# A masked depthwise convolution with taps from a pooled network: another order of the repeated loads, and of the work at the change of batch

### What is the reference?

```python
b, c, h, w = x.shape
pooled = x.mean(axis=(2, 3))
t = pooled @ w1.T
t = gamma * (t - running_mean) * jax.lax.rsqrt(running_var + EPS) + beta
t = jax.nn.relu(t)
wt = t @ w2.T + b2
wt = wt.reshape(b * DIM, 1, K, K) * jnp.tile(MASK, (b, 1, 1, 1))
out = jax.lax.conv_general_dilated(x.reshape(1, b * c, h, w), wt, window_strides=(1, 1), padding=((1, 1), (1, 1)),
                                   feature_group_count=b * DIM, dimension_numbers=('NCHW', 'OIHW', 'NCHW'))
out = out + jnp.tile(bias, (b,))[None, :, None, None]
```

### Which lines change?

- The last 8 of the 27 repeated loads of a batch come between the kept loads, one behind every second of them.
- The sums of the last two kept tiles go to a tile of their own and from there straight to PE as two more columns of the hidden layer; DVE reduces the others earlier, behind its first tap of tile 47, and no longer waits for these two. The `sums` tile is cleared at the start.
- After tile 47 PE makes only the four taps of group 0 (`net_taps(b, 0)`); the other eight follow the first tile of the batch, and ACT copies them one tile later.
- PE runs matmuls whose result nothing reads (`keep_warm`) before the sums come, behind the hidden layer and behind group 0's taps. They write to `conv_ps[0]`.
- The first tile of a group waits for its diagonal matrices one by one.

```diff
--- before.py
+++ after.py
@@ -43,6 +43,7 @@
 PASS = 6
 OUT = 3
 BUSY = TPB - LEAD
+MIXED = 8
 BANK = 512
 HI = 64
 KH = GPB * TAPS // 2
@@ -64,8 +65,14 @@
     before += [("pass", 1, m) for m in range(LEAD)]
     for b in range(B):
         if b < B - 1:
-            todo = [("pass", b + 1, m) for m in range(LEAD, OTHERS)] + [("again", b, j) for j in range(OTHERS)]
-            todo += [("keep", b + 1, r) for r in range(KEEP)]
+            todo = [("pass", b + 1, m) for m in range(LEAD, OTHERS)]
+            todo += [("again", b, j) for j in range(OTHERS - MIXED)]
+
+            late = [("again", b, j) for j in range(OTHERS - MIXED, OTHERS)]
+            for r in range(KEEP):
+                todo.append(("keep", b + 1, r))
+                if r % 2:
+                    todo += late[r // 2:r // 2 + 1]
             for i in range(BUSY):
                 at[b * TPB + i] += todo[len(todo) * i // BUSY:len(todo) * (i + 1) // BUSY]
             nxt = [("pass", b + 2, m) if b + 2 < B else ("again", b + 1, m) for m in range(LEAD)]
@@ -80,6 +87,7 @@
 BEFORE, LOADS = steps()
 LAG = 2
 LATE = 3
+LATEST = 2
 
 
 def slot_of(load):
@@ -140,6 +148,8 @@
         bias_sb = sb("bias_sb", [P, GPB])
         sums = sb("sums", [P, GPB, TPG])
         group_sums = sb("group_sums", [P, GPB])
+
+        late_sums = sb("late_sums", [P, LATEST])
         taps = sb("taps", [P, 2, GPB * TAPS])
         bn = sb("bn", [HI + HID, 8])
         h_sb = sb("h_sb", [HI + HID + 1, 1])
@@ -279,6 +289,7 @@
         def _(gp):
             gp.memset(halo[:, :], 0.0).then_inc(cleared, 1)
             gp.memset(bn[:, :], 1.0).then_inc(cleared, 1)
+            gp.memset(sums[:, :, :], 0.0).then_inc(cleared, 1)
             gp.memset(h_sb[:, :], 1.0).then_inc(ones_set, 1)
             for gg in range(B * GPB):
 
@@ -304,8 +315,10 @@
                 i = KEEP + m if kind == "pass" else m
                 act.wait_ge(landed[s], lands)
 
-                act.activation(slot(s), slot(s), ACT.Copy, accum_out=sums[:, i // TPG, i % TPG:i % TPG + 1])\
-                   .then_inc(pooled, 1)
+                to = sums[:, i // TPG, i % TPG:i % TPG + 1]
+                if KEEP - LATEST <= i < KEEP:
+                    to = late_sums[:, i - KEEP + LATEST:i - KEEP + LATEST + 1]
+                act.activation(slot(s), slot(s), ACT.Copy, accum_out=to).then_inc(pooled, 1)
 
             def store(n):
                 i = n % TPG
@@ -340,6 +353,7 @@
                 act.activation(rows(o, 0, ROWS, 1, W), rows(xt(n), 0, ROWS, 0, W - 1), ACT.Identity, scale=tap(n, 3),
                                bias=bias_sb[:, g:g + 1]).then_inc(started, 1)
 
+            act.wait_ge(cleared, 3)
             first = BEFORE[:TPB]
             for what in first[:LEAD]:
                 pool(what)
@@ -356,11 +370,11 @@
             for n in range(NT):
                 b, i = n // TPB, n % TPB
                 last_of_batch = i == TPB - 1
-                if i == 0:
+                if not last_of_batch:
+                    start(n + 1)
+                if i == 1:
                     set_taps(b, 1)
                     set_taps(b, 2)
-                if not last_of_batch:
-                    start(n + 1)
                 for what in POOLS[n]:
                     pool(what)
                 if last_of_batch and n < NT - 1:
@@ -376,27 +390,44 @@
             def mm(out_ap, lhsT, rhs, start, stop):
                 return nc.tensor.matmul(out_ap, lhsT, rhs, start=start, stop=stop)
 
+            def keep_warm(ps, count):
+
+                for _ in range(count):
+                    mm(ps[0:HID, 0:GPB * HID], w1_sb[:, 0, :], w1_sb[:, :, :], True, True)
+
+            def net_taps(b, part):
+                first, end = PARTS[part]
+                lo = first // KH * HI
+                pe.wait_ge(h_set, 2 * b + (2 if lo else 1))
+                if b:
+                    pe.wait_ge(taps_set, TAPS_SET * (b - 1) + part + 1)
+                for k in range(first, end):
+                    last = mm(taps_ps[part][:, k - first:k - first + 1], w2_sb[lo:lo + HID + 1, k % KH, :],
+                              h_sb[lo:lo + HID + 1, :], True, True)
+                last.then_inc(taps_full, 1)
+
             def net(b):
+
+                if b:
+                    pe.wait_ge(done, b * TPB - 1)
+                    keep_warm(conv_ps[0], 8)
                 pe.wait_ge(summed, b + 1)
+                late_group = (KEEP - 1) // TPG
+                cols = [(g, group_sums[:, g:g + 1]) for g in range(GPB)]
+                cols += [(late_group, late_sums[:, k:k + 1]) for k in range(LATEST)]
                 for lo in (0, HI):
-                    for g in range(GPB):
-                        last = mm(hid_ps[lo:lo + HID, 0:1], w1_sb[:, g, :], group_sums[:, g:g + 1],
-                                  g == 0, g == GPB - 1)
+                    for k, (g, v) in enumerate(cols):
+                        if k == GPB:
+                            pe.wait_ge(pooled, (b + 1) * TPB)
+                        last = mm(hid_ps[lo:lo + HID, 0:1], w1_sb[:, g, :], v, k == 0, k == len(cols) - 1)
                 last.then_inc(hid_full, 1)
-                for part, (first, end) in enumerate(PARTS):
-                    lo = first // KH * HI
-                    pe.wait_ge(h_set, 2 * b + (2 if lo else 1))
-                    if b:
-                        pe.wait_ge(taps_set, TAPS_SET * (b - 1) + part + 1)
-                    for k in range(first, end):
-                        last = mm(taps_ps[part][:, k - first:k - first + 1], w2_sb[lo:lo + HID + 1, k % KH, :],
-                                  h_sb[lo:lo + HID + 1, :], True, True)
-                    last.then_inc(taps_full, 1)
+                keep_warm(conv_ps[0], 2)
+                net_taps(b, 0)
+                keep_warm(conv_ps[0], 6)
 
             pe.wait_ge(const_in, CONSTS)
             pe.wait_ge(pooled, TPB - 5)
-            for _ in range(16):
-                mm(hid_ps[0:HID, 0:GPB * HID], w1_sb[:, 0, :], w1_sb[:, :, :], True, True)
+            keep_warm(conv_ps[0], 16)
             net(0)
 
             for n in range(NT):
@@ -416,6 +447,8 @@
 
                     nr = xr.shape[1] // W
                     for k in ks:
+                        if t == 0 and r == 0:
+                            pe.wait_ge(mats_built, 3 * gg + k + 1)
                         if k == 0:
                             last = mm(ps[:, r * W:(r + nr) * W], d[0], xr, True, False)
                         elif k == 1:
@@ -424,8 +457,6 @@
                             last = mm(rows(ps, r, r + nr, 0, W - 1), d[2], rows(xr, 0, nr, 1, W), False, True)
                     return last
 
-                if t == 0:
-                    pe.wait_ge(mats_built, 3 * gg + 3)
                 if up is not None:
 
                     taps_above(0, up, (0, 1, 2)).then_inc(edge_done, 1)
@@ -438,6 +469,9 @@
                     taps_above(2, x_n[:, W:3 * W], (0,)).then_inc(first_tap_done, 1)
                     taps_above(0, slots[:, lo:lo + 2 * W], (1, 2)).then_inc(edge_done, 1)
                     taps_above(2, x_n[:, W:3 * W], (1, 2)).then_inc(ps_full, 1)
+                if i == 0:
+                    net_taps(b, 1)
+                    net_taps(b, 2)
                 if i == TPB - 1 and n < NT - 1:
                     net(b + 1)
         @block.vector
@@ -465,7 +499,8 @@
             V.tensor_scalar(GAMMA, GAMMA, 1.0 / (H * W), None, ALU.mult).then_inc(bn_set, 1)
 
             def sum_groups(b):
-                dve.wait_ge(pooled, (b + 1) * TPB)
+
+                dve.wait_ge(pooled, (b + 1) * TPB - LATEST)
                 V.tensor_reduce(group_sums[:, :], sums[:, :, :], mybir.AxisListType.X, ALU.add).then_inc(summed, 1)
 
             def add_tap(o, xr, n, k):
@@ -476,12 +511,12 @@
                 ob, ps, x_n = out_buf(n), conv_ps[n % 2], xt(n)
                 dve.wait_ge(started, n + 1)
                 add_tap(ob[:, AF:], x_n[:, AF - W:FREE - W], n, 1).then_inc(b_tap1, 1)
+                if n % TPB == TPB - 1 and n < NT - 1:
+                    sum_groups(n // TPB + 1)
                 dve.wait_ge(b_tap1, n + 1)
                 add_tap(rows(ob, RA, ROWS, 1, W), rows(x_n, RA - 1, ROWS - 1, 0, W - 1), n, 0).then_inc(b_tap0, 1)
                 dve.wait_ge(b_tap0, n + 1)
                 add_tap(rows(ob, RA, ROWS, 0, W - 1), rows(x_n, RA - 1, ROWS - 1, 1, W), n, 2).then_inc(b_done, 1)
-                if n % TPB == TPB - 1 and n < NT - 1:
-                    sum_groups(n // TPB + 1)
                 dve.wait_ge(ps_full, n + 1)
                 V.tensor_tensor(ob[:, 0:AF], ob[:, 0:AF], ps[:, :], ALU.add).then_inc(done, 1)
```

### What did one profiled run look like?

How to read it: one execution, slowest core, us unless ns; L and a number is a source line. 1 busy time by engine, 2 the same in 40 slices (tenths; PEclk the granted TensorE clock), 3 DMA queues, 4 the chain that set the end, 5 groups by cost and what they waited for, 6 DMA issues and landing times.

```text
span 1346.6 us, 8077 instructions
## 1 busy us (share of the span) xinstructions
PE 1067.7 (79%) x2576; PEld 488.6 (36%) x2576; DVE 953.7 (71%) x782; ACT 794.9 (59%) x791; POOL 22.8 (2%) x43
## 2 busy tenths in 40 slices
PE   0003978878599898978599898888769989999998
PEld 0003533333244533433244443333234454444443
DVE  0000777765599777776498876776579978999998
ACT  6887778522677777823377767843267753344443
POOL 0000000000000000000000000000000000000000
PEclk9999999999799899999799899998989989999999
DMA  8999899999999999999999999999999979998555
GB/s 357 422 417 406 325 424 423 416 424 425 386 397 400 371 423 424 423 425 424 424 378 388 380 390 422 424 425 425 425 378 390 386 301 378 375 399 343 205 207 218
DMA packets 100429, 517.61 MB, mean 384 GB/s; under 512 B 11842, under 2 KB 12738, under 8 KB 61988
## 3 DMA queue, kind: packets, MB, share of 16 engines
q1 hardware_dynamic: 45092, 315.76, 58.1%
q10 hardware_dynamic: 55296, 201.35, 36.9%
HBM read 315.74 MB, written 201.33 MB: 384 GB/s over the span
## 4 chain that ended last, share of the span: by engine, by line
DMA 56%; PE 19%; DVE 12%; ACT 8%; SPq 2%; issue 2%; ACTq 1%
DMA out_dram<-outs 42%; PE conv_ps L377 18%; DMA slots<-x_dram 14%; DVE outs L472 9%; ACT outs L340 5%; DVE outs L486 3%; SPq L245 2%; ACT slots L307 2%; PE taps_ps L377 1%; ACT outs L339 1%; ACTq L313 0%; PE hid_ps L377 0%; ACTq L316 0%; ACT h_sb L322 0%; ACTq L335 0%
## 5 line engine op out<-in xcount | busy, mean ns | idle before, releaser
L377 PE MATMUL conv_ps<-slots,mats 128*128 128x510 f32 (+3 forms) x2328 | 1018.6, 596 | 128.4 <-DVE outs L486 127.9
L472 DVE SCALAR_TENSOR_TENSOR outs<-slots,taps,outs 128x1020 f32<-128x1020 f32 (+1 forms) x576 | 738.2, 1282 | 247.0 <-ACT outs L340 233.0
L377 PEld LDWEIGHTS conv_ps<-slots,mats 128*128 128x128 f32 x2328 | 447.1, 195 | 694.3 <-issue 687.1
L307 ACT ACTIVATE slots<-slots 128x2048 f32<-128x2048 f32 x192 | 364.4, 1898 | 67.8 <-DMA slots<-x_dram 67.8
L340 ACT ACTIVATE outs<-slots,bias_sb,taps 128x2040 f32<-128x2040 f32 x192 | 398.0, 2073 | 0.3
L339 ACT ACTIVATE outs<-bias_sb 128x8 f32<-128x8 f32 x192 | 41.4, 215 | 460.6 <-DMA out_dram<-outs 379.1
L486 DVE TENSOR_TENSOR outs<-outs,conv_ps 128x1024 f32<-128x1024 f32 x192 | 233.1, 1214 | 15.1 <-PE conv_ps L377 13.7
L377 PE MATMUL hid_ps<-w_sb 128*48 128x144 f32 x32 | 6.6, 395 | 116.9 <-ACT slots L307 116.9
L469 DVE TENSOR_REDUCE group_sums<-sums 128x3 f32<-128x48 f32 x4 | 0.8, 198 | 112.2 <-ACT slots L307 112.2
L377 PEld LDWEIGHTS hid_ps<-w_sb 128*48 128x48 f32 x32 | 5.6, 179 | 117.7 <-issue 116.9
L295 POOL TENSOR_SCALAR_AFFINE_SELECT mats<-taps 128x128 f32<-128x128 f32 x36 | 22.2, 638 | 1234.4 <-PE conv_ps L377 801.5
(11 more groups left out here) (18 smaller groups left out, 3.8 us busy)
## 6 DMA issues: line engine op xcount, KB each, us to landing
slots<-x_dram SPq DMA_DIRECT2D x300, 1024.0 KB, 9.8
out_dram<-outs ACTq DMA_DIRECT2D x384, 512.0 KB, 8.3
halo<-x_dram SPq DMA_DIRECT2D x12, 64.0 KB, 8.8
w_sb<-w_dram SPq DMA_DIRECT2D x2, 144.0 KB
w_sb<-w_dram SPq DMA_DIRECT2D x1, 72.0 KB
w_sb<-b_dram SPq DMA_DIRECT2D x2, 3.0 KB
bn<-gamma_dram SPq DMA_DIRECT2D x2, 0.2 KB
bn<-beta_dram SPq DMA_DIRECT2D x2, 0.2 KB
```

The costliest lines, as they stand in the source:

```text
L307: act.activation(slot(s), slot(s), ACT.Copy, accum_out=sums[:, i // TPG, i % TPG:i % TPG + 1])\
L377: return nc.tensor.matmul(out_ap, lhsT, rhs, start=start, stop=stop)
L472: return V.scalar_tensor_tensor(o, xr, tap(n, k), o, ALU.mult, ALU.add)
```

### How long did it take before?

| | |
|---|---|
| median of 3 runs | 1346.91 us (1342.91 to 1348.38) |
| profiled execution: its time, span | 1349.41 us, 1346.6 us |
| busy: PE, DVE, ACT, POOL | 1067.7 (79%), 953.7 (71%), 794.9 (59%), 22.8 (2%) us |
| HBM traffic | 315.74 MB read, 201.33 MB written, 384 GB/s over the span |
| chain that ended last | DMA 56%, PE 19%, DVE 12%, ACT 8% |
| sums ready (TENSOR_REDUCE), first and last batch | 129.2 us, 1084.0 us |
| granted TensorE clock, 1080 to 1090, 1090 to 1100, 1100 to 1110 us | 0.73, 0.75, 1.00 |

### What happened to the run time?

The kernel now needs 1.2% less time.

The changed kernel takes 1330.05 us (median of 6 runs, 1326.23 to 1343.01) against 1347.64 us before (median of 6, 1342.91 to 1353.99): ratio 0.9879, 95% interval 0.9831 to 0.9928, that is 17.6 us less by the medians, and 16.3 us (10 to 23) by the ratio. The profiled executions of the two have spans of 1331.8 and 1346.6 us.

The account below looks back on a forecast made before the run. The prediction took the DMA (full at 424 GB/s) and, in the last third of a batch, PE (93 to 97% busy) to bound the kernel in turn; 1346.9 - 18 - 7 = 1322 us, range 1310 to 1336.

Parts of the forecast that it names:

- the new order of the loads: End of each batch: 19 instead of 27 repeated loads ahead of the first kept one, DMA fuller; 18 us less.
- the work at the change of batch: Between batches: eight tap products moved behind the first tile, fillers keep PE busy; 7 us less in all.
- The mechanism: ACT waited 14.4 us for the first kept load behind 27 repeated ones; 20 us less queue would exceed that wait.
- The step that was mis-sized: Last thirds of three batches: 24.4 us less at 424 GB/s, three quarters taken, 18 us.
- the last five tiles: End of each batch: these tiles stay at PE's pace, so only three quarters of 24.4 us was counted.
- 2 us for each of three changes: Change of batch: first tile ends about 3 us earlier, but eight products delay the second; 2 us net each.
- 1 us at the start: Start of the kernel: 1 us less, counted within the 7 us.
- The fillers: Change of batch: filler products keep PE busy, where a tile had run partly at a low clock (granted 0.75).
- The strongest way to slower: Late repeated loads hold up tiles 40 to 47, or fillers delay taps and DMA runs dry; 1356 us; slower 0.03.

### Why was the prediction right, and where a term was too large?

The forecast was 1322 us, in a range of 1310 to 1336, from two terms: 18 us from the new order of the loads and 7 us from the work at the change of batch. Measured were 1330 us: 16 to 18 us less than before, by the ratio or the medians, where 25 were forecast. Both terms came out too large; no error made up for another.

**The main cause is the order of the loads.** Moving eight of the 27 repeated loads of a batch in between the kept ones, and changing nothing else, took the kernel from 1348.2 to 1334.6 us, ratio 0.9907 (0.9883 to 0.9932). The new work at the change of batch alone took it to 1342.3 us, ratio 0.996 (0.994 to 0.998). That is 12.5 and 5.4 us, together about the whole.

**The mechanism was the one forecast.** ACT works in the order of the tiles, and before the change it stopped in each of the three batches at the first kept load of the next one, which stood at the end of a queue of repeated loads. It stood for 14.4, 12.3 and 12.5 us there; with four repeated loads moved it stood for 2.7, 4.0 and 1.7 us, and with eight not at all at that place. The Trainium skill says in "DMA: Bandwidth & Descriptors", section "Queues, rings and completion order", that on each DMA engine a queue's descriptors are consumed in ring order, and by that rule a load waits for those ahead in its queue. The trace agrees: four loads less took 11.7, 8.3 and 10.8 us off the wait, about 4 x 2.5 us (1 MB at 424 GB/s takes 2.5 us), and loads issued from 300 to 310 us took 34.8 us to land before the change (median of four) and 11.5 us with the new order alone (a single one).

**The wait itself was not the loss.** While ACT stood still, the DMA moved 426 to 428 GB/s. The loss came behind it: the loads had run ahead of the tiles, one load and one store a tile were left, and in tiles 30 to 39 of the second batch the DMA moved 381 GB/s with PE busy 96% of the time. With the new order these tiles ran at 422 GB/s, at PE 90% busy. Since each of these kernels has moved about 439 MB at the end of the third batch, the time up to there is the mean rate alone: 405 GB/s and 1084.1 us before, 409 GB/s and 1071.5 us with the order alone, 407 GB/s and 1077.7 us with the change of batch alone.

**The step that was mis-sized** is the share of the stretches that would be filled. The prediction reckoned that the last thirds of the three batches would take 24.4 us less at the full 424 GB/s, and took three quarters of that, 18 us, since only the last five tiles would stay at PE's pace. The order alone brought 12.5 us, about half. The rates say the same: over the same tiles, 27 to 47, the three batches ran at 399, 394 and 393 GB/s before, which is 25.3 us longer than at 424, and at 414, 409 and 408 with the order alone, which leaves 11.7 us of it; so 13.6 us were won. With the whole change it was 410, 404 and 406, which leaves 15.0 us.

Most of what is left lies in tiles 39 to 47. In the second batch they still ran at 394 GB/s with the order alone (401 up to tile 43, 387 behind it) and 392 in the changed kernel, where 424 had been assumed for all but the last five. The last five kept loads are each let go by one finished tile, 40 to 44, with no repeated load beside them. By the kernel's code the three loads behind them are let go singly too, by tiles 45 to 47: that makes eight such tiles, not five. With the eight repeated loads placed behind later kept loads, tiles 39 to 47 rose to 415 and 411 GB/s in two of the three batches. That speaks for the missing company as the cause there, but it isn't shown beyond these two, since in the first batch they fell from 405 to 391. And tiles 27 to 30 then fell to about 350, and the kernel took 1343.4 us. So eight loads are too few to fill the whole stretch, or the place of the gap matters; which of the two isn't settled.

**The change of batch** was forecast at 2 us for each of three changes and 1 us at the start. With it alone 5.4 us were measured (3 to 8). The forecast took the 13.6 us from tile 47 to the next first tile for all three changes; that is the last one, and the other two took 12.2 and 12.6 us before. In the profiled execution with both parts, the first tile came 9.1 us behind tile 47 at the last change, and 1.6 us went back to the eight late tap products in the three tiles behind it, so 2.9 us were left; at the second change 2.1 us were left. At the first change 1.7 us were lost, since the first tile came no sooner (12.3 against 12.2 us) and the products still cost their time. At the start the first tile ended as before (142.5 and 142.6 us) and the fourth 1.5 us later, so the 1 us counted there didn't come. Together that is 1.7 us of the 7 in this execution; with the change of batch alone the same sum is 4.5 us.

**The fillers** were taken to keep PE at full clock. They did at two of three changes, where the granted clock stayed at 1.00, the level of 2.4 GHz; without them it was 0.69 on average at these two, a part of the stretch at the level of 1.2 GHz, and the first tile ended 2 us later. At the first change the clock fell with them too (0.72 on average, 0.50 from 446 to 452 us). That they shorten the whole kernel wasn't shown.

The strongest way to slower, late repeated loads that hold up tiles 40 to 47, did not come about: behind the first load of the kernel ACT waited 2.2 us at most for a load that it pools, and no wait for a tile's own load stands in the profile.

### What carries over to other kernels?

Where one queue serves two uses and an engine takes its work in a fixed order, look for the load that the engine waits for longest and for what stands ahead of it; the price may show only later, as a stretch in which the queue has too little left to ask for. Count in bytes: if the DMA is what bounds the kernel, a gain is a higher mean rate between two points with the same bytes moved, and each window shows where it comes from and where it is given back. Take the windows from tile to tile, the same tiles before and after: a stretch between two round times can leave out the very wait that the change removes. A shorter step at a change of stage is worth its full length only where nothing that follows it is paid for by it.

### What was not expected of the hardware?

The DMA's busy share does not tell a full DMA from a slower one. The two queues of the kernel before (packets, MB, share of 16 engines; q1 loads, q10 stores), from 840 to 940 us:

```profile
q1 hardware_dynamic: 3769, 26.96, 63.9%
q10 hardware_dynamic: 4224, 15.41, 37.7%
```

and from 674.88 to 765.41 us:

```profile
q1 hardware_dynamic: 2425, 17.18, 51.4%
q10 hardware_dynamic: 4805, 17.49, 47.6%
```

The shares add up to 101.6% at 424 GB/s, and to 99.0% at 383 GB/s. For each full share the loads moved 26.96 MB / (100 us x 0.639) = 422 GB/s in the first and 17.18 MB / (90.53 us x 0.514) = 369 GB/s in the second; the stores 409 and 406. Only the rate shows that the second stretch had something to give. What makes a load's packets last longer there isn't shown.

The granted clock was not the same at like places: the same filler work left it at 0.72 at the first change of batch and at 1.00 at the two others, and with the change of batch alone it was 1.00, 0.84 and 1.00.
